# Text values in tiles of 128 tokens, moved to item rows by DMA, and a reordered seam between two stages

**Trace summary.** The page is one execution under the profiler, slowest core; times in us unless marked ns, Lnnn a source line. Parts: engine busy times, 40 slices in busy tenths (PEclk is TensorE's granted clock), DMA queues, the critical chain, the costliest instruction groups (busy, mean ns, idle before and its releaser), DMA issues. The chain is left out here.

```text
span 1954.8 us, 65819 instructions
## 1 busy us (share of the span) xinstructions
PE 1850.8 (95%) x24910; PEld 1386.4 (71%) x24910; DVE 1501.3 (77%) x3818; ACT 1336.1 (68%) x3002; POOL 1302.3 (67%) x1746
## 2 busy tenths in 40 slices
PE   5899999999999999999999999878899999999988
PEld 3677777777777777777777777754566666666666
DVE  3789988888988898988899888566756666666552
ACT  1377777777777778777777777227677677767762
POOL 4788778778787777877787777543645554554343
PEclk8799999999999999999999999989999999999999
DMA  7000000100001000010000000347655656465520
GB/s 240 10 12 2 2 3 2 55 2 3 2 3 56 2 2 2 2 56 2 2 3 2 9 12 10 101 139 201 181 152 141 165 154 167 128 178 146 146 59 19
DMA packets 99892, 125.63 MB, mean 64 GB/s; under 512 B 7373, under 2 KB 87515, under 8 KB 95185
## 3 DMA queue, kind: packets, MB, share of 16 engines
q1 hardware_dynamic: 98382, 118.96, 22.1%
q0 software_dynamic: 1200, 2.46, 0.4%
HBM read 66.88 MB, written 54.51 MB: 62 GB/s over the span
## 5 line engine op out<-in xcount | busy, mean ns | idle before, releaser
L614 POOL TENSOR_TENSOR sc_all<-sc_all,ext_all 77x924 f32<-77x924 f32 x160 | 316.9, 1981 | 39.2 <-DVE sc_all L1706 37.6
L854 ACT ACTIVATE pT<-bank 77x462 f32<-77x462 f32 x320 | 159.0, 546 | 167.5 <-PE bank L1065 166.8
L911 ACT ACTIVATE ej<-ej,mn 128x159 f32<-128x159 f32 x480 | 198.3, 419 | 47.8 <-DVE mn L1884 47.6
L1706 DVE TENSOR_TENSOR sc_all<-bank,cst 77x924 f32<-77x924 f32 x160 | 178.0, 1113 | 62.0 <-PE bank L1055 61.7
L1143 PE MATMUL bank<-wc,gel 128*128 128x192 f32 (+1 forms) x1200 | 216.8, 331 | 5.4 <-DVE qk_all L1763 3.3
L1143 PEld LDWEIGHTS bank<-wc,gel 128*128 128x128 f32 (+1 forms) x1200 | 196.8, 187 | 14.8 <-issue 10.4
L619 POOL TENSOR_TENSOR sc_all<-sc_all,mx 77x924 f32<-77x924 f32 x80 | 138.6, 1732 | 82.8 <-DVE mx L1711 82.7
L1711 DVE TENSOR_REDUCE mx<-sc_all 77x12 f32<-77x924 f32 x160 | 175.8, 1099 | 0.3 <-POOL sc_all L614 0.2
L1065 PE MATMUL bank<-cst,sc_all 77*77 77x77 f32 x1920 | 162.8, 235 | 9.0 <-DVE sc_all L1706 9.0
L1065 PEld LDWEIGHTS bank<-cst,sc_all 77*77 77x77 f32 x1920 | 158.2, 151 | 17.8 <-issue 11.0
L848 ACT ACTIVATE sc_all<-sc_all 77x924 f32<-77x924 f32 x160 | 156.0, 975 | 1.3
(11 more groups left out here) (187 smaller groups left out, 5065.0 us busy)
## 6 DMA issues: line engine op xcount, KB each, us to landing
pos_scratch<-pos_out SPq DMA_DIRECT2D x128, 285.0 KB, 4.4
pos_in<-pos_scratch SPq DMA_DIRECT2D x32, 954.0 KB, 5.4
pos_scratch<-pos_left SPq DMA_DIRECT2D x64, 142.5 KB, 3.2
pos_in<-pos_scratch SPq DMA_DIRECT2D x32, 238.5 KB, 6.3
row<-in_rows SPq DMA_DIRECT2D x5, 672.0 KB, 5.2
pat<-in_patches SPq DMA_DIRECT2D x21, 153.0 KB
qk_all<-h_in SPq DMA_DIRECT2D x32, 96.0 KB
out<-yj SPq DMA_DIRECT2D x32, 96.0 KB
```

The source lines that it names most:

```text
L614: nc.gpsimd.tensor_tensor(sc[:, k, :, :], sc[:, k, :, :], e.broadcast_to([TXT, NH, TXT]), ALU.add).then_inc(biased.sem, 1)
L854: nc.scalar.activation(pT[:, 6 * half:6 * half + 6, :].rearrange("p h k -> p (h k)"), bank[half][0:TXT, 0:6 * TXT], ACT.Identity).then_inc ...
L911: nc.scalar.activation(e, e, ACT.Exp, bias=mn[:, p, k:k + 1], scale=-1.0, accum_out=dn[:, p, k:k + 1]).then_inc(ex_ok.sem, 1)
L1706: V.tensor_tensor(dst, src, msk, ALU.mult).then_inc(masked.sem, 1)
```

**Old kernel.**

| | us |
|---|---|
| Time before, median of 3 (lowest, highest) | 1958.17 (1953.89, 1958.79) |
| Profiled execution, its own time | 1956.59 |
| Span of its profile | 1954.8 |
| TensorE busy (matmul) | 1850.8 |
| VectorE busy | 1501.3 |
| ScalarE busy | 1336.1 |
| GpSimd busy | 1302.3 |

**Task.**

```python
h = tok_ref(x)                                    # 32 items x 82 image tokens, width 192, layer norm
h = concat([h, txt_ref(x_txt, ...)], axis=1)      # 32 x 77 text tokens, five transformer layers, 12 heads of 16
h = h + attn_ref(layernorm(h), ...)               # 159 tokens an item, relative positions, 12 heads
h = h + ffn_ref(layernorm(h), ...)                # 192 -> 768 -> 192

# in each text layer
q, k, v = split(h @ c_attn_w[i] + c_attn_b[i], 3)
p = softmax(causal(q @ k.T * scale) + ext_mask)
n = layernorm(h + (p @ v) @ c_proj_w[i] + c_proj_b[i])
h = layernorm(n + gelu(n @ c_fc_w[i] + c_fc_b[i]) @ mlp_proj_w[i] + mlp_proj_b[i])

# positions in the joint attention
r_head = einsum('td,dnh->tnh', position_embeds, r_kernel)
pos_score = rel_shift_gather(einsum('bind,tnd->bnit', q + r_r_bias * SCALE, r_head), s, shift=1)
```

**Change tried.** The value product of the text is made for the five tiles of a group (128, 128, 128, 128 and 104 tokens), in five of the eight units, and not for each item. VectorE adds the bias into `v_out`, three buffers, and DMAs on SyncE's queue move the rows to each item's slot of `v_tok`, one or two DMAs an item. VectorE divides the weighted sum before it scales the keys. The relative products move from the start into the units before the first step. The preparation moves into the units (1, 0) to (1, 2) behind the last step; the first item's positions are computed between the last three embedding tiles, and the joint stage's lead is one step, not three. `pos_out` has two buffers. In the odd joint steps GpSimd normalises the first heads ahead of the norms, and VectorE adds all positions ahead of the norms. Some buffers share memory. The weights of later layers are loaded at fixed units, so that the moves can share the queue.

```diff
+VALUE_AT = {1: (0, 2), 4: (0, 3), 5: (0, 4), 6: (1, 0), 7: (1, 1)}
+REL_AT = {(-1, 1): (0, 1), (-1, 2): (2, 3), (-1, 5): (4, 5)}
+PREP_AT = {(1, 0): (0, 1), (1, 1): (2, 3), (1, 2): (4, 5)}
+EMBED_LAST = 18
-        pos_out = sb("pos_out", [128, NH, WIN])
+        pos_out = [pv_all[:, 0:NH * WIN].rearrange("p (h w) -> p h w", h=NH), pos_odd[:, :, :]]
-        steps = range(-3, B)
+        steps = range(-1, B)
# SyncE
+            def move_value(n):
+                s, i = n // G, n % G
+                need(sp, pv_ps, 0, n - RING + 1)
+                for j, p0, k, r0 in value_pieces(i):
+                    need(sp, v_sb, s, j + 1)
+                    sp.dma_start(v_tok[r0:r0 + k, n % RING, :, :].rearrange("p h e -> p (h e)"),
+                                 v_out[p0:p0 + k, (NTL * s + j) % 3, :, :].rearrange("p h e -> p (h e)")).then_inc(v_in[n % RING].sem, 16)
...
+            for t in range(-1, STEPS):
+                for i in range(G):
+                    if 0 <= G * t + i + 1 < G * STEPS:
+                        move_value(G * t + i + 1)
+                    for l in range(2, LAYERS):
+                        if (t, i) == (GROUPS * (l - 1) + 1, 5):
+                            need(sp, h_ok, GROUPS * (l - 1) - 1, NTL)
+                            load_layer(l)
# TensorE
-            def value(s, i):
...
+            def value(s, j, n):
+                m, l = tile_rows(j), s // GROUPS
+                cols, out = slice(128 * j, 128 * j + m), bank[4][0:m, 0:D]
...
+                need(pe, aT_sb, 0, min(n - 2, G * STEPS))
+                need(pe, v_sb, s, j)
+                mm(out, hT[:, s % 2, 0, cols], wa[:, l % 2, A_V:A_V + D], start=True, stop=False)
+                mm(out, hT[:, s % 2, 1, cols], wa[:, l % 2, A_V + D:A_V + 2 * D], start=False, stop=True).then_inc(v_ps.sem, 1)
...
-                pe.wait_ge(v_sb.sem, min(n + 3, G * STEPS))
+                value_moved(pe, n)
+                pe.wait_ge(v_sb.sem, valued_by[(n + 3) // G, (n + 3) % G])
...
+            position_pair(0, 0)
+            embed_tile(EMBED_LAST)
+            position_pair(0, 1)
+            embed_tile(EMBED_LAST + 1)
...
+            position_pair(0, 2)
...
# VectorE
+            def value(s, j):
+                m, l, k = tile_rows(j), s // GROUPS, NTL * s + j
+                need(dve, v_ps, s, j + 1)
+                if k >= 3:
+                    for n in items_of(k - 3):
+                        value_moved(dve, n)
...
+                    if 0 <= n - 3 < G * STEPS:
+                        attend(n - 3)
                     if i == 1 and is_group(t):
                         keys(t, 1)
                     if i == 5 and is_group(t + 1):
                         keys(t + 1, 0)
-                    if 0 <= n - 3 < G * STEPS:
-                        attend(n - 3)
...
+                    if i in VALUE_AT and is_group(t + VALUE_AT[i][0]):
+                        value(t + VALUE_AT[i][0], VALUE_AT[i][1])
                     if is_group(t):
-                        value(t, i)
                         maximum(t, i)
```

More of the change, by code:

```diff
@@ L265, in early_fusion, with turn_bank @@
                         transposed[which, t + lag, j] = len(transposed)
-        def turn_bank(which, j):
+        valued_by, count = {}, 0
+        for t in range(-1, STEPS + 2):
+            for i in range(G):
+                valued_by[t, i] = count
+                count += i in VALUE_AT and is_group(t + VALUE_AT[i][0])
+        def turn_bank(which, s, j):
+            if which == "h" and s == 0:
+                return FIRST_BANK[j]
             return 2 if which == "n" and j < 3 else 3
@@ L289, in early_fusion, with value_pieces, items_of, value_moved @@
         text_pieces = [sum(len(pieces(g * GT + 128 * j, tile_rows(j), TXT, IMG)) for j in range(NTL)) for g in range(GROUPS)]
+        def value_pieces(i):
+            out, at_ = [], i * TXT
+            while at_ < (i + 1) * TXT:
+                k = min(128 - at_ % 128, (i + 1) * TXT - at_)
+                out.append((at_ // 128, at_ % 128, k, at_ - i * TXT))
+                at_ += k
+            return out
+        v_pieces = [[0] for r in range(RING)]
+        for n in range(G * STEPS):
+            v_pieces[n % RING].append(v_pieces[n % RING][-1] + len(value_pieces(n % G)))
+        def items_of(k):
+            first, j = G * (k // NTL), k % NTL
+            return range(first + 128 * j // TXT, first + (128 * j + tile_rows(j) - 1) // TXT + 1)
+        def value_moved(engine, n):
+            engine.wait_ge(v_in[n % RING].sem, 16 * v_pieces[n % RING][n // RING + 1])
         def text_over(engine):
@@ L403, in positions_of @@
             if unit < 4:
-                dst = pos_out[:, 3 * unit:3 * unit + 2, :]
+                dst = pos_out[n % 2][:, 3 * unit:3 * unit + 2, :]
             else:
                 first = 2 if unit == 4 else 5
-                dst = pos_out[:, first:first + 7:6, :]
+                dst = pos_out[n % 2][:, first:first + 7:6, :]
             return dst, bank[unit % 4][:, 0:2 * WIN].rearrange("p (h w) -> p h w", h=2)
@@ L542, in write_left @@
                                      ).then_inc(left_written[q % 2].sem, 16)
+            def move_value(n):
[6 more added lines that the diff above has]
+            for t in range(-1, STEPS):
+                for i in range(G):
+                    if 0 <= G * t + i + 1 < G * STEPS:
[4 more added lines that the diff above has]
+                            load_layer(l)
+                    if i == 5 and t >= STEPS - 2:
+                        for j in range(NTL):
+                            store_text(t - STEPS + 2, j)
+            for j in range(NTL):
+                store_text(GROUPS - 2, j)
+            need(sp, v_ps, STEPS - 1, NTL)
+            sp.dma_start(prep[:, 0:P_W], w_prep).then_inc(prep_in.sem, 16)
+            for t in range(2):
+                for i in range(G):
+                    for e in EMBED_AT.get((t, i), ()):
+                        load_patches(e + PAT)
+                        if e >= 3:
+                            store_image(e - 3)
+                    if (t, i) in TILES_IN_AT:
+                        need(sp, s_ps, STEPS - 1, G)
+                        sp.wait_ge(h_stored[0].sem, 16 * text_pieces[0])
+                        for r in range(3):
+                            sp.wait_ge(e_out[r].sem, 16 * e_pieces[r][1])
+                    for k in TILES_IN_AT.get((t, i), ()):
+                        load_tile(k)
+                    if i in DOWN_AT and STEPS + t + DOWN_AT[i][0] == STEPS - 1:
+                        store_text(GROUPS - 1, DOWN_AT[i][1])
+            for e in range(EMBED_LAST - 3, EMBED_LAST):
+                store_image(e)
+            write_positions(0)
+            for e in range(EMBED_LAST, ETL):
+                store_image(e)
+            write_left(0)
+            text_over(sp)
             def read_positions(n):
@@ L559, in store_result @@
                 sp.dma_start(out_rows[first:first + rows_of(k), :], yj[0:rows_of(k), k % 3, :]).then_inc(y_out[k % 3].sem, 16)
+            read_positions(0)
+            for k in front_jobs(0):
+                load_tile(k)
             for u in steps:
@@ L715, in _ @@
                         embed_root(e)
+                    if (t - STEPS, i) == (1, 4):
+                        for e in range(EMBED_LAST, ETL):
+                            embed_root(e)
                     for k in FRONT_SCALE_AT.get((t - STEPS, i), ()):
@@ L758, in _ @@
                 early = u % 2 == 0
+                if is_item(u - 1) and not early:
+                    normalise(u - 1, 0)
                 for k in jobs(WO_AT, u - 1):
                     attention_norm(k)
-                if is_item(u - 1) and not early:
-                    normalise(u - 1, 0)
                 for k in jobs(BACK_AT, u):
@@ L862, in turned, with copy_positions, copy_left @@
                                      ACT.Identity).then_inc(xt_ok.sem, 1)
+            def copy_positions(n, unit):
+                need(act, pos_ps, n, unit + 1)
+                positions_written(act, n - 2)
+                dst, src = positions_of(n, unit)
+                nc.scalar.activation(dst, src, ACT.Identity).then_inc(pos_act.sem, 1)
+            def copy_left(q, part):
+                need(act, left_ps, q, part + 1)
+                left_stored(act, q - 1)
+                dst, src = left_of(1, part)
+                nc.scalar.activation(dst, src, ACT.Identity).then_inc(left_act.sem, 1)
+            nc.scalar.activation(primer[:, 0:1], cst[0:1, 0:1], ACT.Identity)
             for t in range(-1, STEPS + 2):
@@ L891, in _ @@
                         need(act, biased, STEPS - 1, G)
-                        need(act, front_pads, 3, 0)
+                        act.wait_ge(pads.sem, FRONT_PADS)
+                    for k in PREP_AT.get((t - STEPS, i), ()):
+                        need(act, tw_ps, k, 1)
```

(155 more changed lines are left out.)

172 lines of the change are left out of this document (57 added, 115 removed).

**Estimate beforehand.** The prediction took TensorE to set the pace of the text and to bind the joint steps. From 1958 us it took 40 (text), 15 (seam), 4 (start) and 2 (joint steps), giving 1897 us, range 1862 to 1932.

**After the run.** Run time stayed within half a per cent, up by 0.28%.

The changed kernel takes 1962.14 us (median of 10, 1960.24 to 1964.95) against 1957.84 us before (10 runs): a ratio of 1.0028, with a 95% interval of 1.0018 to 1.0038. The forecast was 1897 us. The kernel became slower by 4 us.

The account below looks back on a forecast made before the run.

Parts of the forecast that it names:

- the reordered joint steps would gain 2 us: Joint stage: the reordered steps stay bound by TensorE and give 2 us.
- TensorE sets the pace of the text: Text: TensorE, busy 1042.65 of 1065 us, sets the pace; taking out 60 of 160 value products gives 40 us.
- 57 us were counted as the most: Text: 60 removed value products at 0.95 us each, product plus wait, give at most 57 us; 40 us counted.
- VectorE would lose 60 additions of 0.35 us, 21 us: Text: VectorE loses 21 us of additions, less than TensorE loses, and will hold up units with two norms.
- a wait of 0.24 us for the division goes with each product: Text: the weight load before each value product waits for VectorE's division, 9.8 us for 41 units, 0.24 us each.
- the moves to the items' rows stay off the path: Text: moves are asked for about three units, some 20 us, before being read, on nearly idle DMA engines; no cost.
- the seam would give 15 us: Seam, 1260 to 1325 us: preparing and first positions among the last embeddings partly cover the first DRAM round trip, 15 us.
- the start would give 4 us: Start: the text no longer waits for the relative products, 4 us.
- The way named for a slower kernel: Text: late moves make every unit wait 1 us, losing 160 us; kernel about 2055 us; chance of slower 0.06.

Follow-up runs that it names:

- the short division: The kernel before, with VectorE's second division of every text item cut from 77 columns to one: 1923.42 us, 0.9833 of before.

**Why the forecast of 1897 us was wrong.**

**The main cause of the measured outcome.** What the text gained, the reordered joint steps lost. From VectorE's first masking of scores to its last the text became 19.3 us shorter, and the 31 joint steps became 17.5 us longer; a start 3.4 us later and a seam between the two stages 1.5 us longer took nearly all of the rest. With the old orders of VectorE and GpSimd in the joint steps put back, and nothing else, the changed kernel took 1942.4 us. The forecast had 61 us of gain: 40 in the text, 15 in the seam, 4 at the start and 2 in the joint steps.

**That the reordered joint steps would gain 2 us, since TensorE bounds them: wrong, and the sign was wrong.** VectorE now makes all twelve main position additions before it starts the attention norms. The norm is the head of a long chain, norm, GpSimd's root and residual, hidden norm, and TensorE's next transposes, and in a step with two norms it starts 1.46 us later; TensorE waits 1.55 us instead of 0.54 us for the result, and the step takes 20.23 us instead of 18.97 us. The seven steps of this kind lost 11.9 of the 17.5 us. With VectorE's order alone put back the changed kernel took 1946.9 us, with GpSimd's alone 1967.0 us, and with both 1942.4 us, 0.9938 of the kernel before. So the two orders together are the whole loss. VectorE's is the larger part of it, and GpSimd's new order pays only while VectorE's norms are late: beside VectorE's old order it costs the rest, some 5 us. That TensorE is busy most of the joint stage said nothing on this: in two stretches of about twelve steps it is busy 228.8 us of 231 before and 228.6 us of 237 after, so what was added is waiting.

**That TensorE sets the pace of the text, as it is busy 98% of it: this step failed.** At 60 products of 0.71 us and a wait of 0.24 us each, 57 us were counted as the most. From these the forecast took 17 us, since VectorE would hold up the units that carry two norms, and counted on 40. But the units with two norms are 0, 2 and 3 of the eight, just the three that lost their product, and they became shorter by 0.10, 0.28 and 0.18 us and not by 0.95 us: 11 us in 20 steps. With half of the value product left out of the kernel before, which takes 53 us from TensorE and touches nothing else, only 16 us came out, and with 77 us taken from VectorE's second division, 32 us. The text runs in units in which the engines hand work to each other, and the unit's length is set by a different one each time:
- In unit 2 TensorE now waits for VectorE's first norm. The value product stood between the transposes and the down product, while VectorE masked, divided and added; with it gone, the down product waits 0.33 us for the add that frees bank 7. VectorE's second division cut to one column in the changed kernel takes this unit from 7.69 to 7.22 us.
- In unit 0 GpSimd's bias addition of 1.98 us holds VectorE's maximum, and the subtraction `u` of the first norm, which stands ahead of the maximum, stretches until that addition has ended (1.14 us in place of 0.42 us, and 1.61 us with the short division); the unit is 8.41 us whether TensorE or VectorE is given less work (8.42 us before), and 8.32 us in the changed kernel with or without the shorter division. Unit 3 joins it once its product is gone (7.80 us, also with the shorter division). No run took work from GpSimd itself.
- Units 4, 5 and 7 kept their products, and their lengths (8.57, 6.88 and 6.35 us) too.
- Units 1 and 6 kept their products as well, and became shorter by 0.22 and 0.11 us, some 7 us in 20 steps. In unit 1 VectorE now divides before it scales the keys, and the value product starts 2.94 us behind the masking and not 3.18 us. So a part of the text's gain came from another part of the change; no run isolated it.

The 0.71 us of a removed product was read from the right rows. What was missing was what stood behind each of them in its own unit.

**That VectorE would lose 60 additions of 0.35 us, 21 us: they went, but most of their time came back in other instructions.** In units 0, 2 and 3 the subtraction of the maximum, which reads two tensors from SBUF, now starts 0.2 us into GpSimd's `x` and not just at its end. It took 1.28 to 1.29 us in all 48 instances of the steps 3 to 18, against 1.12 us before. By VectorE's busy share between 125 and 1190 us, its work in a step of eight units fell from 53.16 to 52.80 us, by 0.36 us and not by three additions of 0.35 us. Unit 0 of a step before, and after:

```profile
808.52 0.51 POOL L645 TENSOR_TENSOR x<-u,rs 128x192 f32<-128x192 f32 x1
808.98 1.12 DVE L1716 TENSOR_TENSOR sc_all<-sc_all,mx 77x924 f32<-77x924 f32 x1
...
797.37 0.51 POOL L708 TENSOR_TENSOR x<-u,rs 128x192 f32<-128x192 f32 x1
797.57 1.28 DVE L1822 TENSOR_TENSOR sc_all<-sc_all,mx 77x924 f32<-77x924 f32 x1
```

**That a wait of 0.24 us for the division goes with each product: mis-sized, and in part turned into another wait.** The 9.8 us behind it, for 41 units, are the idle time of the weight load, part of which passes while TensorE still works on the product ahead. The product itself waited 4.6 us, 0.11 us a unit, so that by these rows 49 us and not 57 us was the most. The waits in 300 us of text, in all, times, longest; the first row is of before:

```profile
PE bank L1102 <- DVE aT L1775: 4.6, 15, 0.5
...
PE bank L1222 <- DVE r L1830: 6.0, 16, 0.6
...
PE bank L1182 <- DVE at_all L1881: 2.1, 10, 0.2
...
DVE v_out L1892 <- PE bank L1183: 1.1, 4, 0.3
```

The value product's wait for the division fell from 4.6 us to 2.1 us, and the down product's wait for the bank came in its place, 6.0 us.

**That the moves to the items' rows stay off the path: right.** No wait of the compute engines in the text is put down to one of them, and the kernel before, which has no moves, gave as little when work was taken from TensorE (16 of 53 us).

**That the seam would give 15 us: wrong, it gave nothing.** The preparation and the first positions did move ahead, but the end of the seam is set by other work. The changed kernel's waits from the last masking to the first content:

```profile
ACT tk L1046 <- POOL vl L793: 13.0, 1, 13.0
...
PE bank L1339 <- DVE pos_odd L1941: 10.2, 1, 10.2
...
POOL vj L790 <- DMA h_in<-ue_oe: 9.3, 1, 9.3
```

GpSimd's clearing of the joint buffers waits 9.3 us for the stores of the last image rows, and VectorE's and ScalarE's first joint work waits behind it (10.3 and 13.0 us); TensorE then stands 10.2 us for a copy of the second item's positions. The last embeddings and their stores were moved behind the positions in SyncE's and VectorE's queues. This is read from the trace; no run isolated it.

**That the start would give 4 us, as the text no longer waits for the relative products: wrong, it gave nothing.** TensorE's first transposes of text rows wait for those rows, and began at 25.73 us before and at 25.64 us after:

```profile
17.22 6.77 PE L1037 MATMUL bank<-gel 96*128 96x317 f32 x16 [4.70 <-DVE rel L1689]
25.73 0.30 PE L1163 MATMUL bank<-cst,h_all 128*128 128x128 f32 x1 [1.74 <-DVE h_all L1679]
...
25.64 0.45 PE L1244 MATMUL bank<-cst,h_all 128*128 128x128 f32 x1 [25.64 <-DVE h_all L1788]
26.52 3.53 PE L1112 MATMUL bank<-gel 96*128 96x317 f32 x8
```

The relative products filled that wait before; now they stand behind it, in three blocks of 2.4 to 3.5 us ahead of the first masking, which comes 3.4 us later. The first masking of the second step stands at 92.7 us against 93.4 us before, but at 94.3 to 95.6 us in the traces of the three kernels with joint orders put back, which begin as the changed kernel does. No run put the relative products back.

**The way named for a slower kernel, late moves that hold every unit 1 us, didn't come to pass.** The kernel became slower in the joint steps, on which the forecast had spent one clause.

**What to carry to other kernels.**

Where engines hand work to each other in units, price a removed instruction unit by unit: look at what the instruction behind it waits for, and count only the time until that is ready; a busy share of 98% doesn't make an engine the pace. Read each reordering in a diff for the chain whose head it moves later, even if the engine that it concerns has time to spare: here an order that put six additions ahead of a norm, together with GpSimd's, cost 17.5 us of the 19.3 us that the text had gained. Work moved out of the way of an engine gains only if that engine isn't idle there anyway, as at the start. And test a change of the order of two engines apart, since one order was better or worse according to the other.

**What the runs showed of the hardware.**

VectorE's subtraction `u`, which reads two tensors from SBUF, takes 0.42 to 0.46 us alone, and up to 2.0 us while GpSimd's bias addition runs (up to 1.55 us before, 1.58 us in the changed kernel, 2.01 us with the short division); in the traces before and after it then ends 0.21 to 0.25 us behind the addition. The instructions between, the add `r` from PSUM and SBUF (0.35 us) and the statistics (0.36 us), run at their usual length beside the same addition, as the changed kernel's timeline has it:

```profile
794.37 0.35 DVE L1830 TENSOR_TENSOR r<-bank,hb 128x192 f32<-128x192 f32 x1
794.75 0.36 DVE L1832 BATCH_NORM_STATS2 st<-r 128x6 f32<-128x192 f32 x1
795.15 0.18 DVE L1835 BATCH_NORM_AGGREGATE mv<-st 128x2 f32<-128x6 f32 x1
795.37 1.14 DVE L1838 SCALAR_TENSOR_TENSOR u<-r,mv,row 128x192 f32<-128x192 f32 x1
...
794.31 1.98 POOL L677 TENSOR_TENSOR sc_all<-sc_all,ext_all 77x924 f32<-77x924 f32 x1
```

The Trainium skill, in "SBUF — State Buffer", section "Who interferes with whom", states that a VectorE instruction with two SBUF inputs contends with a GpSimd instruction that reads SBUF; the page's section "Summary: rules for kernel authors" adds that the second of the two to issue blocks until the first finishes. The trace agrees: 795.37 us plus 1.14 us is 0.22 us behind the addition's end at 796.29 us. So work taken from VectorE ahead of such an instruction can come back inside it: 0.47 us did so in unit 0 with the short division, and 0.16 us of a removed addition in the subtraction of the maximum.
